# Grouped experts: hidden activations made in two halves of 256 tokens, with a wait for each half

### What is the reference?

```python
combine = _route(xf, router_weight, router_bias)      # 4 of 16 experts per token, from 2 of 4 groups
out = jnp.zeros_like(xf)
for e in range(E):
    g = xf @ w_gate[e].T
    u = xf @ w_up[e].T
    y_e = jax.nn.silu(g) * u @ w_down[e].T
    out = out + combine[:, e:e + 1] * y_e
```

### Which lines change?

`h`, `hh` and `hl` are each made by two instructions of 256 columns in place of one of 512, each with a semaphore increment of its own. The rounded copy waits for each half of `h`, the rest for each half of the copy, and the second product waits for the first half of the rest before its first matmul and for the second half before the third of its four tiles. The gate stays one instruction of 512 columns. The counts of the other waits on these three semaphores are doubled.

```diff
@@ -1809,6 +1809,7 @@
     UP = KD * I3
     WE = 2 * UP + D
     LG_BANK, PARKED, FIRST_JOIN = 7, 3, 4
+    HALVES = (slice(0, GROUP // 2), slice(GROUP // 2, GROUP))
     count = [0]
     with ctx:
         q = GroupedRouter(c, ctx)
@@ -1888,7 +1889,7 @@
         def _(pe):
             def rise(e, par, g):
                 n = e * NG + g
-                pe.wait_ge(*h_put(n - 1))
+                pe.wait_ge(*h_put(2 * (n - 1)))
                 pe.wait_ge(*w_rest(e + 1))
                 if isinstance(e, int) and e == 0:
                     pe.wait_ge(*rest_put(g + 1))
@@ -1905,11 +1906,13 @@
                 for g in range(NG):
                     following(rise, e, par, g, more)
                     n = e * NG + g
-                    pe.wait_ge(*h_rest(n + 1))
+                    pe.wait_ge(*h_rest(2 * n + 1))
                     pe.wait_ge(*y_added(n * TPG))
                     if isinstance(e, int) and e == 0 and g == 0:
                         pe.wait_ge(*scored(1))
                     for tt in range(TPG):
+                        if tt == TPG // 2:
+                            pe.wait_ge(*h_rest(2 * n + 2))
                         rows = slice(tt * P, (tt + 1) * P)
                         for a, (hp, wp) in enumerate(((hh, wh), (hl, wh), (hh, wl))):
                             ins = nc.tensor.matmul(c.ps[:, 4 + tt, 0:D], hp[:, g % 2, rows], wp[:, par, 2 * UP:WE],
@@ -1929,7 +1932,7 @@
             def gate(e, par, g):
                 n = e * NG + g
                 act.wait_ge(*h_done(n + 1))
-                act.wait_ge(*h_put(n - 1))
+                act.wait_ge(*h_put(2 * (n - 1)))
                 nc.scalar.activation(sg[:, g % 2], c.ps[:, 2 * (g % 2), :], ACT.Silu).then_inc(gated.sem, 1)
 
             def put_aside(n):
@@ -1944,9 +1947,10 @@
                     n = e * NG + g
                     if isinstance(n, int) and 0 < n <= PARKED * NG:
                         put_aside(n - 1)
-                    act.wait_ge(*h_put(n + 1))
                     act.wait_ge(*y_done(TPG * (n - 1)))
-                    nc.scalar.copy(hh[:, g % 2], h[:, g % 2]).then_inc(h_lead.sem, 1)
+                    for half, cols in enumerate(HALVES):
+                        act.wait_ge(*h_put(2 * n + half + 1))
+                        nc.scalar.copy(hh[:, g % 2, cols], h[:, g % 2, cols]).then_inc(h_lead.sem, 1)
                     if g == 1 and more:
                         lead(e + 1, 1 - par, (e + 1 - (1 - par)) // 2)
 
@@ -1964,9 +1968,10 @@
 
             def expert(e, par, more, parks):
                 for g in range(NG):
-                    pool.wait_ge(*h_lead(e * NG + g + 1))
-                    nc.gpsimd.tensor_tensor(hl[:, g % 2], h[:, g % 2], hh[:, g % 2].bitcast(F32), ALU.subtract
-                                            ).then_inc(h_rest.sem, 1)
+                    for half, cols in enumerate(HALVES):
+                        pool.wait_ge(*h_lead(2 * (e * NG + g) + half + 1))
+                        nc.gpsimd.tensor_tensor(hl[:, g % 2, cols], h[:, g % 2, cols], hh[:, g % 2, cols].bitcast(F32),
+                                                ALU.subtract).then_inc(h_rest.sem, 1)
                     if isinstance(e, int) and e == 0 and g == 0:
                         divide.rest_x(pool, 3)
                     if g == 1 and more:
@@ -1974,16 +1979,17 @@
 
             divide.rest_x(pool, 2)
             experts(pool, expert)
-            pool.wait_ge(*h_rest(NG * E3))
+            pool.wait_ge(*h_rest(2 * NG * E3))
 
         @block.vector
         def _(dve):
             def multiply(e, par, g):
                 n = e * NG + g
                 dve.wait_ge(*gated(n + 1))
-                dve.wait_ge(*h_rest(n - 1))
-                nc.vector.tensor_tensor(h[:, g % 2], sg[:, g % 2], c.ps[:, 2 * (g % 2) + 1, :], ALU.mult
-                                        ).then_inc(h_put.sem, 1)
+                dve.wait_ge(*h_rest(2 * (n - 1)))
+                for cols in HALVES:
+                    nc.vector.tensor_tensor(h[:, g % 2, cols], sg[:, g % 2, cols], c.ps[:, 2 * (g % 2) + 1, cols],
+                                            ALU.mult).then_inc(h_put.sem, 1)
 
             def expert(e, par, more, parks):
                 if parked(e):
@@ -2032,8 +2038,10 @@
         sgn.spent(16 * E3 // 2)
     for sgn in (w_lead, w_rest):
         sgn.spent(E3)
-    for sgn in (h_done, gated, h_put, h_lead, h_rest):
+    for sgn in (h_done, gated):
         sgn.spent(NG * E3)
+    for sgn in (h_put, h_lead, h_rest):
+        sgn.spent(2 * NG * E3)
     y_done.spent(TPG * NG * E3)
     y_added.spent(TPG * NG * E3)
```

### What did one profiled run look like?

How to read it: one execution, slowest core, us unless ns; L and a number is a source line. 1 busy time by engine, 2 the same in 40 slices (tenths; PEclk the granted TensorE clock), 3 DMA queues, 4 the chain that set the end, 5 groups by cost and what they waited for, 6 DMA issues and landing times. The chain is left out here.

```text
span 2494.7 us, 42800 instructions
## 1 busy us (share of the span) xinstructions
PE 2210.0 (89%) x13592; PEld 1635.8 (66%) x13593; DVE 1241.2 (50%) x2762; ACT 1043.3 (42%) x2555; POOL 536.4 (22%) x556
## 2 busy tenths in 40 slices
PE   7998399569898999899898998999999499889998
PEld 4664398444465784466686664679999256568887
DVE  4664300369876328877434674200000466567764
ACT  1654133214465523476532664224444046554332
POOL 1000300320122530022551000130000510054443
PEclk9999699789999999999999999999999799999999
DMA  6551143110000000000005541023221735110001
GB/s 194 168 161 71 48 169 108 48 42 0 26 0 15 26 17 0 14 12 0 16 1 130 134 100 75 24 93 109 107 107 36 188 93 129 37 28 20 26 26 34
DMA packets 78555, 164.28 MB, mean 66 GB/s; under 512 B 15264, under 2 KB 58368, under 8 KB 68832
## 3 DMA queue, kind: packets, MB, share of 16 engines
q1 hardware_dynamic: 69456, 140.68, 18.8%
q0 software_dynamic: 7680, 20.98, 2.7%
q10 hardware_dynamic: 1296, 1.02, 0.2%
HBM read 114.96 MB, written 47.32 MB: 65 GB/s over the span
## 5 line engine op out<-in xcount | busy, mean ns | idle before, releaser
L1089 DVE TENSOR_REDUCE xa_mx<-ps 128x2 f32<-128x512 f32 x384 | 247.0, 686 | 83.6 <-PE ps L819 81.5
L1005 ACT ACTIVATE xn_tok<-ps 128x512 f32<-128x512 f32 x384 | 211.2, 603 | 52.7 <-PE ps L827 50.5
L142 PE MATMUL ps<-ones 128*128 128x384 f32 (+1 forms) x432 | 152.6, 479 | 64.5 <-DMA xn_tok<-rows_out,rows_back 26.9
L2250 PE MATMUL ps<-lo_w,lp_hs 128*128 128x512 f32 x384 | 176.1, 610 | 4.4 <-ACT lp_hs L2297 2.8
L819 PE MATMUL ps<-xa_ks,xa_qs 48*128 48x256 f32 (+1 forms) x768 | 157.1, 319 | 23.0 <-DVE xa_mx L1089 7.4
L1598 ACT ACTIVATE xn_T<-ps,ex_b 128x128 f32<-128x128 f32 x296 | 108.7, 367 | 149.0 <-PE ps L1553 128.4
L819 PEld LDWEIGHTS ps<-xa_ks,xa_qs 48*128 48x128 f32 (+1 forms) x768 | 106.1, 190 | 94.9 <-DVE xa_mx L1089 54.0
L142 PEld LDWEIGHTS ps<-ones 128*128 128x128 f32 x432 | 85.0, 218 | 104.0 <-issue 38.6
L827 PE MATMUL ps<-xa_qs,xa_ks 49*128 49x256 f32 (+1 forms) x768 | 150.6, 316 | 1.7 <-ACT xn_tok L1005 1.7
L1625 DVE TENSOR_TENSOR room<-ps,ex_b 128x256 f32 x37 | 15.7, 425 | 255.9 <-PE ps L1560 249.1
L1553 PEld LDWEIGHTS ps<-xn_T,ex_w 128*128 128x128 f32 x1184 | 137.9, 192 | 4.5 <-issue 2.6
(11 more groups left out here) (385 smaller groups left out, 5085.9 us busy)
## 6 DMA issues: line engine op xcount, KB each, us to landing
xa_ks<-x_keys SPq DMA_DIRECT2D x144, 128.0 KB
xa_qs<-x_queries SPq DMA_DIRECT2D x144, 128.0 KB, 3.8
ex_w<-in_L0f_w_dram SPq DMA_DIRECT2D x16, 1024.0 KB, 6.8
ex_w<-in_L2f_w_dram SPq DMA_DIRECT2D x16, 1024.0 KB, 6.8
x_keys<-xa_khl SPq DMA_DIRECT2D x24, 512.0 KB, 4.4
x_queries<-xa_qhl SPq DMA_DIRECT2D x24, 512.0 KB, 2.9
ex_stage<-rows_in POOLq DMA_DIRECT2D x64, 128.0 KB, 2.3
ge_w<-in_L3f_w_dram SPq DMA_DIRECT2D x16, 384.0 KB, 3.0
```

Source lines behind the costliest of these rows:

```text
L142: self.nc.tensor.matmul(self.ps[:, bank, 0:wide * P], self.ones[:], self.ones[:].unsqueeze(1).to_broadcast([P, wide, P]), start=True, stop ...
L1005: nc.scalar.activation(pT[:, h % SLOTS].rearrange("p k q -> p (k q)"), c.ps[:, S_BANK + (HEADS * b + n) % 3], ACT.Exp).then_inc(exped.sem, 1)
L1089: nc.vector.tensor_reduce(mx[:, half, :, col], c.ps[:, M_BANK + h % 2].rearrange("p (t n) -> p t n", t=2), AX_X, ALU.max).then_inc(max_put ...
L2250: ins = nc.tensor.matmul(c.ps[:, 3 * tt + n, :], hs[:, k, tt * P:(tt + 1) * P], wqkv[:, k, n * INNER:(n + 1) * INNER], start=(k == 0), sto ...
```

### How fast was the old version?

| | |
|---|---|
| median of three | 2497.32 us |
| span of the profiled execution | 2494.7 us |
| PE busy over the span | 2210.0 us (89%) |
| DVE, ACT, POOL busy over the span | 1241.2, 1043.3, 536.4 us |
| first and last start of a `ge_hl` | 2207.0 and 2482.2 us |
| PE, DVE, ACT, POOL busy in 2348 to 2480 us | 132.00, 81.87, 43.22, 54.65 us |
| duration of a `ge_hl` (128 x 512), min / median / max | 1262 / 1292 / 3311 ns |
| the three longest waits of TensorE for `ge_hl`, 2206 to 2480 us | 2.69, 2.65 and 2.05 us |
| granted clock of PE in 2348 to 2480 us | 1.00 |

### Faster or slower?

The kernel needs nearly the same time, 0.16% less.

The changed kernel took 2494.6 us and the kernel before 2498.95 us, each the median of 20 runs. The ratio is 0.9984 (95% interval 0.9977 to 0.9991), which is 4.0 us (2.2 to 5.7) less; the two medians lie 4.35 us apart. It is a small gain within 0.2%; the prediction was 2494.3 us and a gain of 3.0 us.

The account below looks back on a forecast made before the run. TensorE was taken as busy without a gap in the later groups, so only its gaps ahead of the second product, 12.7 us, could shrink. 2497.3 - 4.0 (gains) + 1.0 (VectorE's extra instructions) = 2494.3 us, range 2491.0 to 2498.0.

Parts of the forecast that it names:

- No gain where TensorE has no gaps: From 2348 to 2480 us TensorE is busy without a gap, so halves buy nothing in these groups.
- The second wait in the middle of the product: Slower case: it breaks TensorE's gapless stream, 0.15 us in each of 64 groups, giving 2502.9 us; slower by over 0.2%: 0.04.
- Three router gaps, 0.6 us each: Ahead of the second product beside the router: three gaps, 7.4 us together, each shrink about 0.6 us, together 1.8.
- The stretch of the parked additions: Between 2270 and 2348 us, VectorE busy 60.23 of 78 us: its extra instructions take 1.0 us back.
- small ones worth 1.0 us in sum: The smaller gaps ahead of the second product, 3.3 us together, give an estimated gain of 1.0 us.
- The cost of the extra instructions: 64 added instructions each on VectorE, ScalarE and GpSimd; only VectorE's could matter, between 2270 and 2348 us: 1.0 us lost.
- the 0.1 us that the prediction took: Estimated cost of GpSimd's second instruction for the rest, taken off the gain at each of the three router gaps.
- The last group, 1.2 us: Gap of 1.97 us at the end: overlap brings the rest 0.4 to 0.5 us forward, half a product is hidden.

### Why was the prediction right in its sum, and wrong in three of its terms?

The change gained 4.0 us (2.2 to 5.7) of 2499, where 3.0 were forecast. With the layers ahead of it left out and this layer run eight times, it gained 3.2 us per layer. The cause is shorter waits of TensorE for the rest of h: 97.9 us in eight layers before, 75.4 after. Of the 3.2 us, 2.0 lie where VectorE adds the parked results (136.5 us per layer before, 134.5 after), 1.0 in the last two groups (8.45 and 7.43) and 0.2 beside the router (81.8 and 81.6). Without the parked additions the middle one of these parts takes 133.8 us in both kernels, so the gain there comes from the gaps that these additions made.

- **No gain where TensorE has no gaps: right.** From expert 12 to the last two groups a layer takes 58.52 us before and after, at 4.2 us a group. The second wait in the middle of the product, the strongest way to a slower kernel, costs nothing there.
- **Three router gaps, 0.6 us each: mis-sized.** They were 2.05, 2.69 and 2.65 us long and became 1.45, 2.85 and 0.83, and a new one of 1.70 us came in the middle of a second product, so the three gave 0.6 us and not 1.8. The step that failed was to let each of the three gaps shrink for itself. What ends these waits is VectorE: GpSimd's rest comes out a fixed time after VectorE's router instruction beside it has ended, in the repeated layers 1.12 to 1.15 us for a whole rest and 0.58 to 0.61 us for a half. This is read from the traces, as no run left the router's instructions out. A half is thus about 0.54 us early, but VectorE runs its own string of instructions without a pause and at the same pace: up to the end of the one that holds the second rest the string takes 15.6 us before (from 2222.54 us) and 15.7 after (from 2226.26). Counted from its start, the product behind the first gap begins at 9.7 us before and 9.1 after, the one behind the second at 16.8 and 16.4. So the 0.6 us won at the first gap are waited out at the second. And a rest in two halves can be held twice: in the new gap the second half took 2.77 us, where a half that nothing holds takes 0.7. The Trainium skill, "SBUF — State Buffer", section "SBUF: two separate sides", states that VectorE and GpSimd share a pair of ports as an exclusive lock, and that a VectorE instruction with two inputs in SBUF that starts first keeps it to its end against a GpSimd one that reads SBUF. The trace agrees: the instruction that the halves of 2.77 us waited for multiplies two SBUF tensors, and they ended 0.59 us after it.
- **Beside the router, the clock took back most of what was left.** In layers in which the granted clock did not fall there, experts 0 to 3 took 80.4 us before and 79.3 after, 1.1 us less. But in the repeated layers of the changed kernel it fell to 0.50 in all eight, about the second long gap, and before in five of eight. The prediction has no term for this. Whether the change makes the fall more frequent was not tested.
- **The stretch of the parked additions: wrong sign.** The prediction took 1.0 us back for VectorE's extra instructions there. It was where the most was gained. Four times per layer one addition is held up beside GpSimd's rest of the weights (1.82 us for 0.5), h starts late, and the chain from h to the product of 2.93 us left a gap of 0.4 us in TensorE (0.56 over the usual pace); in halves the chain takes 2.37 us and the gap closes. The prediction had counted these gaps among small ones worth 1.0 us in sum and didn't say what made them. With the parked additions left out the kernel before lost all four gaps, and 2.8 us per layer. With one wait of TensorE for both halves 1.5 of the 2.0 us stay, and with only the rest in halves all of them.
- **The cost of the extra instructions: right in size by luck, wrong in place.** With h and the copy whole and only the rest in halves, the layer was 1.0 us shorter than in the changed kernel. That 1.0 us lies beside the router (80.6 us against 81.6), and none of it where the parked results are added. Between layers in which the clock was low equally long it is 0.7 to 0.9 us, so most of it is not the clock. Which instruction carries it was not separated. The split of the rest itself costs 0.15 us where nothing holds it (1.41 us for two halves against 1.26), near the 0.1 us that the prediction took.
- **The last group, 1.2 us: near in size, and for another reason.** The gap went from 1.97 to 1.71 us, not to under 1. Making TensorE wait for both halves left that gap at 1.71, so the early start hides nothing there: the product also waits for VectorE's four additions of the previous group, whose last ends at 2484.06 us where the product starts at 2484.20. From the start of the last but one product to the issue of the store the time fell from 6.85 to 6.05 us, by 0.8; the half us beyond the gap goes with TensorE's clock, granted at 0.80 over the end before and at 1.00 after. In the repeated layers the clock fell at the end in seven of eight before and in none of the changed kernel, and the end took 8.45 and 7.43 us in the mean. That the shorter wait keeps the clock up is likely from these counts but not shown: with the parked additions left out, it fell in three of eight layers before and again in none after.

The sum came out by luck, as the errors cancel: the router gave 0.2 us where 1.8 were forecast for its long gaps alone, and the parked stretch gave 2.0 where 1.0 was taken back. Luck too is how near 2494.3 lies to the measured 2494.6: it was reckoned from 2497.3 us, the median of three runs, and the median of twenty was 2498.95.

### What carries over to other kernels?

Before splitting a step to shorten a wait, write down for each gap what makes the step late: a chain too long (halves help by the overlap), a hold by another engine that goes on at its own pace (the first half comes a little earlier after each hold, but the gain of one gap is waited out at the next), or a second condition on the same instruction (halves help nothing). Try splitting only the last step of the chain first: in the repeated layers the rest alone in halves gained 4.2 us per layer and all three steps in halves 3.2 (the rest alone was not run in the whole kernel). Where a layer is a ninth of a noisy kernel, run it several times in one program and compare those, part by part.

### What did the runs show of the hardware?

- While VectorE works on the router, a rest of GpSimd that is held up (over 0.15 us longer than alone) ends a fixed time after one of VectorE's instructions on two SBUF inputs: 1.12 to 1.15 us for the whole rest (48 cases in the eight layers before) and 0.58 to 0.61 us for a half (96 in the changed kernel). Alone they take 1.26 and 0.72 us.
- Splitting an instruction of GpSimd lets VectorE in between: with only the rest in halves, the first half ended at about 1515.6 us, VectorE's instruction of 2.28 us started at 1515.62, and the second half took 2.87 us in place of 0.7. The two halves took 4.82 us, where the whole one at that place took 2.60 us in the kernel before.
- The split itself is cheap where nothing holds the engines: 0.75 us for two halves of h against 0.69 whole, 0.71 against 0.62 for the copy, 1.41 against 1.26 for the rest (last group).
- TensorE's granted clock fell to 0.50, its lower level, for a few us after some of the long gaps beside the router and not after others of the same length. In the eight layers before it fell after the gap of 2.2 us in three, after the one of 2.85 us in two and after the one of 2.8 us in five. The pairs of matmuls of the first product then started 0.85 us apart and not 0.46, a loss of about 1.5 us each time unless a wait followed that took it up. So two traces of one layer can differ by 1.5 us or more with the same gaps.
